# Expert order fixed after 20 sequences, expert tiles in groups of five, routing table built eight pairs at a time

## What was changed

The expert order is set after 20 sequences rather than 24, so `tail` begins four steps earlier and SHARE becomes 5 rather than 6. The pieces of the first expert move to other tails, and so do the measurements of the second. The attention loop becomes straight code, and the tile loop holds two groups of five tiles. The one-hot rows are made for eight pairs by one instruction in f16, eight pairs contiguous in the last dimension, with the token number multiplied in by an instruction of its own. The turning and folding of the output weights leaves the setup for the first attention step (the copies that go with it do too), a Silu on a dummy follows the last softmax, and the first fetches no longer wait for the whole token table.

```diff
-EARLY = 24
+EARLY = 20
 ORDER_STEP = EARLY + 3
 SHARE = EARLY * 2 * SEQ // (P * EXPERTS)
...
-RING = 32
+GROUP = 8
+RING = 4
...
-            straight(-3, 4)
-            with eng.Fori(2, (EARLY + 2) // 2) as k:
-                for u in range(2):
-                    step(*(At(k, u).plus(d) for d in (3, 2, 1, 0, -1, -2, -3)), None)
-            straight(EARLY + 2, SEQS + 3)
+            straight(-3, SEQS + 3)
...
-            of = group(0)
-            for s in range(SHARE):
-                tile(s, of, s)
-            with eng.Fori(1, EXPERTS - 2) as j:
-                of = experts(j + 1, j + 2)
+            for j in range(2):
+                of = group(j)
                 for s in range(SHARE):
-                    step(*(At(j * (SHARE // 2) + s // 2, s % 2).plus(d) for d in (-1, 0, 1, 2)), of, s)
+                    tile(SHARE * j + s, of, s)
+            with eng.Fori(1, (EXPERTS - 2) // 2) as k:
+                for g in range(2):
+                    of = experts(2 * k + g + 1, 2 * k + g + 2)
+                    for s in range(SHARE):
+                        n = SHARE * g + s
+                        step(*(At(k * SHARE + n // 2, n % 2).plus(d) for d in (-1, 0, 1, 2)), of, s)
             of = group(EXPERTS - 2)
             for s in range(SHARE):
                 tile(SHARE * (EXPERTS - 2) + s, of, s)
             first = SHARE * (EXPERTS - 1)
-            tile(first, None, 0)
-            tile(first + 1, None, 1)
-            with eng.Fori(first // 2 + 1, (TILES - 3) // 2) as k:
+            for s in range(3):
+                tile(first + s, None, s)
+            with eng.Fori((first + 3) // 2, (TILES - 3) // 2) as k:
...
-                if tail == 5:
-                    second_weights(0, early_expert[0], 1)
+                if tail == 9:
+                    second_weights(0, early_expert[0], 3)
...
-                if tail == 4:
+                if tail == 6:
                     eng.wait_ge(order_sb, 1)
                     early_expert.append(expert_at(eng, 0))
                     second_weights(0, early_expert[0], 0)
-                if tail == 5:
-                    second_weights(0, early_expert[0], 3)
-                    second_weights(0, early_expert[0], 4)
+                if tail == 7:
+                    second_weights(0, early_expert[0], 1)
+                if tail == 8:
+                    second_weights(0, early_expert[0], 2)
...
-            eng.wait_ge(tok_sb, 1)
             for u in range(2):
                 eng.wait_ge(x2_out[u], 16 * (SEQS // 2))
...
+            def turn_output_weights():
+                for m in range(KC):
+                    for c in range(KC):
+                        mm = eng.transpose(S[0][:, (m * KC + c) * P:(m * KC + c + 1) * P], wo_s[:, c, m * P:(m + 1) * P], ident[:, :])
+                mm.then_inc(r_turned, 1)
+
+            def fold_output_weights():
                 eng.wait_ge(r_flat, 2)
-                for n in range(KC + 1):
+                for n in range(KC):
                     for m in range(KC):
-                        turned_w = wo_t[:, m, n * P:(n + 1) * P] if n < KC else proj_t[:, m, :]
-                        mm = eng.matmul(PT[1][:, n * EXPERTS:(n + 1) * EXPERTS], turned_w, centred_r[:, m, :], start=(m == 0),
-                                        stop=(m == KC - 1))
+                        mm = eng.matmul(PT[1][:, n * EXPERTS:(n + 1) * EXPERTS], wo_t[:, m, n * P:(n + 1) * P], centred_r[:, m, :],
+                                        start=(m == 0), stop=(m == KC - 1))
                 mm.then_inc(r_fold, 1)
                 eng.wait_ge(r_put, 2)
                 eng.wait_ge(value_b, 1)
                 for c in range(KC):
-                    mm = eng.matmul(S[1][:, 0:WIDE], value_bias[:, c, :], wo_s[:, c, :], start=(c == 0), stop=(c == KC - 1))
+                    mm = eng.matmul(OB[:, 0:WIDE], value_bias[:, c, :], wo_s[:, c, :], start=(c == 0), stop=(c == KC - 1))
                 mm.then_inc(row_const, 1)
...
+                    if isinstance(front.i, int) and front.i == 0:
+                        turn_output_weights()
...
+                    if isinstance(front.i, int) and front.i == 0:
+                        fold_output_weights()
...
-            for c in range(PAIRS):
-                eng.wait_ge(oh_lo, c + 1)
-                eng.wait_ge(oh_hi, c + 1)
-                mm = eng.matmul(bank[4][:, (c % 2) * TILES:(c % 2 + 1) * TILES], onehot_lo[:, c % RING, :], onehot_hi[:, c % RING, 0:TILES],
-                                start=(c == 0), stop=(c == PAIRS - 1), skip_group_check=True)
+            for g in range(PAIRS // GROUP):
+                eng.wait_ge(oh_lo, g + 1)
+                eng.wait_ge(oh_token, g + 1)
+                for c in range(GROUP):
+                    n = g * GROUP + c
+                    mm = eng.matmul(bank[4][:, (n % 2) * TILES:(n % 2 + 1) * TILES], onehot_lo[g % RING][:, :, c],
+                                    onehot_token[g % RING][:, :, c], start=(n == 0), stop=(n == PAIRS - 1), skip_group_check=True)
                 mm.then_inc(tab_mm, 1)
...
-                if tail == 4:
-                    eng.wait_ge(order_sb, 1)
-                    early_expert.append(expert_at(eng, 0))
-                    scale_piece(0, early_expert[0], 0)
-                    first_part(0, early_expert[0], 0)
-                if tail == 5:
+                if tail == 9:
                     scale_piece(0, early_expert[0], 3)
                     first_part(0, early_expert[0], 3)
...
+                if tail == 5:
+                    eng.wait_ge(order_sb, 1)
+                    early_expert.append(expert_at(eng, 0))
+                    scale_piece(0, early_expert[0], 0)
+                    first_part(0, early_expert[0], 0)
+                if tail == 6:
+                    scale_piece(0, early_expert[0], 1)
+                    first_part(0, early_expert[0], 1)
+                if tail == 7:
                     scale_piece(0, early_expert[0], 2)
                     first_part(0, early_expert[0], 2)
-                if tail == 6:
+                if tail == 9:
                     scale_piece(0, early_expert[0], 5)
                     first_part(0, early_expert[0], 5)
...
+            eng.wait_ge(c_exp, SEQS)
+            eng.activation(silu_table[:, :], exp_sum, ACT.Silu).then_inc(table_in, 1)
...
-                if prep is not None and prep[2] is not None and s == PIECES - 1:
+                if prep is not None and prep[2] is not None and s == SHARE - 1:
...
-                if tail == 5:
-                    measure(early_expert[1], 0)
-                    measure(early_expert[1], 1)
-                if tail == 6:
+                if tail == 9:
                     measure(early_expert[1], 4)
+                if tail == 10:
+                    exponents_of(1)
...
-                if tail == 5:
-                    measure(early_expert[1], 2)
-                    measure(early_expert[1], 3)
-                if tail == 7:
-                    measure(early_expert[1], 5)
-                    exponents_of(1)
...
-                if tail in (0, 1, 2):
-                    measure(early_expert[0], 2 * tail)
-                    measure(early_expert[0], 2 * tail + 1)
+                    measure(early_expert[0], 0)
+                if tail == 1:
+                    measure(early_expert[0], 1)
+                    measure(early_expert[0], 2)
                 if tail == 2:
+                    measure(early_expert[0], 3)
+                    measure(early_expert[0], 4)
+                if tail == 3:
+                    measure(early_expert[0], 5)
                     exponents_of(0)
-                if tail == 3:
-                    scale_of(0, VB[:, 0:D])
                 if tail == 4:
+                    scale_of(0, FIRST_EXPONENTS)
+                if tail == 7:
                     early_expert.append(expert_at(eng, 1))
+                    measure(early_expert[1], 0)
+                if tail == 8:
+                    measure(early_expert[1], 1)
+                    measure(early_expert[1], 2)
+                    measure(early_expert[1], 3)
+                if tail == 9:
+                    measure(early_expert[1], 5)
...
-            for c in range(PAIRS):
-                if c >= RING:
-                    eng.wait_ge(tab_mm, c - RING + 1)
-                eng.tensor_scalar(onehot_lo[:, c % RING, :], iota_h[:, :], lo_f[:, c:c + 1], None, ALU.is_equal).then_inc(oh_lo, 1)
-                eng.tensor_scalar(onehot_hi[:, c % RING, 0:TILES], iota_h[:, 0:TILES], hi_f[:, c:c + 1], token_of[:, c:c + 1], ALU.is_equal,
-                                  ALU.mult).then_inc(oh_hi, 1)
-
-            scale_of(1, bank[5][:, 0:2 * P])
-            eng.wait_ge(tab_mm, PAIRS)
+            done(eng.tensor_copy(hi_h, hi_i))
+            done(eng.scalar_tensor_tensor(out=lo_h, in0=hi_h, scalar=-float(P), in1=pos_f, op0=ALU.mult, op1=ALU.add))
+
+            for g in range(PAIRS // GROUP):
```

(116 more changed lines are left out.)

## The program it belongs to

```python
h1, h2 = (ids * 31 + 7) % 16384, (ids * 131 + 13) % 16384
h = 0.5 * (weight[h1] @ proj + weight[h2] @ proj)
x = layernorm(h)
y = layernorm(x) * ln_w + ln_b
q, k, v = y @ wq, y @ wk, y @ wv                      # per head
a = softmax(causal(q @ k.T / sqrt(16))) @ v
h = h + (a @ wo + x)
t = layernorm(h)
top_w, top_idx = top_k(softmax(t @ router_w.T), 2)
h = h + sum over the two experts e of top_w * (silu(t @ gate_w[e].T) * (t @ up_w[e].T)) @ down_w[e].T
```

## Where the time went without the edit

| what | before |
|---|---|
| median of the runs | 849.39 us |
| the profiled execution, its span | 843.71 us, 841.6 us |
| TensorE matmul busy | 763.6 us (91%) |
| VectorE busy | 643.4 us (76%) |
| ScalarE busy | 552.1 us (66%) |
| GpSimd busy | 481.2 us (57%) |
| span in which the routing stage's narrow matmuls wait | about 370 to 407 us |

### Its profile

How to read it: one execution, slowest core, us unless ns; L and a number is a source line. 1 busy time by engine, 2 the same in 40 slices (tenths; PEclk the granted TensorE clock), 3 DMA queues, 4 the chain that set the end, 5 groups by cost and what they waited for, 6 DMA issues and landing times. The chain is left out here.

```text
span 841.6 us, 30729 instructions
## 1 busy us (share of the span) xinstructions
PE 763.6 (91%) x9561; PEld 645.2 (77%) x9562; DVE 643.4 (76%) x2020; ACT 552.1 (66%) x1384; POOL 481.2 (57%) x668
## 2 busy tenths in 40 slices
PE   4899999999999988835599999999999999999995
PEld 2577777777777766512599999999999999999994
DVE  2478888888888889789688897888877665665663
ACT  2377777777777866830578787786878555555552
POOL 5356666666566654430477676777767654554542
PEclk9599999999999999855799999999999999999998
DMA  4605992111111110000023222222223323223232
GB/s 115 178 15 146 273 268 77 33 42 34 31 31 31 34 32 29 27 32 1 23 43 45 49 44 44 39 48 38 49 38 52 50 42 50 44 44 50 41 47 26
DMA packets 48935, 49.19 MB, mean 58 GB/s; under 512 B 14736, under 2 KB 43408, under 8 KB 48880
## 3 DMA queue, kind: packets, MB, share of 16 engines
q0 software_dynamic: 15680, 20.80, 15.3%
q1 hardware_dynamic: 33200, 27.69, 10.9%
HBM read 30.60 MB, written 17.86 MB: 58 GB/s over the span
## 5 line engine op out<-in xcount | busy, mean ns | idle before, releaser
L893 PE MATMUL bank<-region,gu_all 128*128 128x128 f16 x4686 | 276.4, 219 | 7.0 <-DVE region L1522 3.5
L893 PEld LDWEIGHTS bank<-region,gu_all 128*128 x4686 | 266.9, 97 | 14.5 <-issue 10.5
L630 POOL DMA_INDIRECT out_hidden<-region,row_idx x71 | 118.6, 1670 | 74.5 <-DVE region L1552 42.3
L917 PE MATMUL bank<-down_all,region 128*128 x1207 | 143.3, 273 | 3.3 <-DVE region L1534 2.5
L1522 DVE SCALAR_TENSOR_TENSOR region<-bank,tile_gain,region 128x384 f32<-128x384 f32 x142 | 86.6, 616 | 61.3 <-ACT region L1139 47.2
L917 PEld LDWEIGHTS bank<-down_all,region 128*128 128x128 f16 x1207 | 114.8, 98 | 16.8 <-issue 4.5
L1136 ACT ACTIVATE region<-bank,tile_gain 128x384 f32<-128x384 f32 (+1 forms) x142 | 74.7, 526 | 79.0 <-PE bank L893 75.9
L619 POOL DMA_INDIRECT region<-normed_tokens,tok_idx x71 | 71.1, 1002 | 85.5 <-DVE tok_of L1495 32.7
L1222 DVE TENSOR_REDUCE region<-bank 128x4 f32<-128x512 f32 x128 | 85.1, 685 | 23.4 <-PE bank L729 22.2
L543 POOL DMA_INDIRECT region<-in_emb,gathered_idx x64 | 65.1, 1017 | 35.1 <-POOL gathered_idx L540 25.3
L739 PE MATMUL bank<-ident,region 128*128 128x128 f32 x512 | 81.4, 283 | 1.3 <-ACT region L1014 1.3
(11 more groups left out here) (232 smaller groups left out, 1400.3 us busy)
## 6 DMA issues: line engine op xcount, KB each, us to landing
gu_all<-in_gate_up SPq DMA_DIRECT2D x16, 352.0 KB
normed_tokens<-x_row SPq DMA_DIRECT2D x32, 129.0 KB, 2.1
gu_all<-in_gate_up SPq DMA_DIRECT2D x16, 256.0 KB
down_all<-in_down SPq DMA_DIRECT2D x8, 512.0 KB
out_hidden<-hidden SPq DMA_DIRECT2D x32, 128.0 KB, 1.9
region<-normed_tokens,tok_idx POOLq DMA_INDIRECT x71, 2.8
out_hidden<-region,row_idx POOLq DMA_INDIRECT x71, 3.9
region<-in_emb,gathered_idx POOLq DMA_INDIRECT x64, 2.5
```

The costliest lines, as they stand in the source:

```text
L630: eng.indirect_dma_start(out=out, out_offset=bass.IndirectOffsetOnAxis(ap=row_idx[:, at.u:at.u + 1], axis=0), in_=y_s[:, at.u, :], in_offs ...
L893: mm = eng.matmul(out, parts[c][w_part], xe_t[:, at.u, (x_part * KC + c) * P:(x_part * KC + c + 1) * P], start=(c == 0 and x_part + w_part ...
L917: mm = eng.matmul(bank[6][:, 0:D], h_part[:, half, c * P:(c + 1) * P], parts[c][w_part], start=(half == 0 and c == 0 and h_part is h_hi an ...
```

## Timing with the edit

The edit cost 2.0% of the run time.

The changed kernel takes 865.85 us (median of four, 864.82 to 872.33) against 849.4 us: a ratio of 1.0204, 95% interval 1.015 to 1.0257. It is slower by about 16 us.

What follows compares the result with a forecast made beforehand. VectorE's one-hot stage was taken as wholly on the path, TensorE as the experts' limit. Terms summed to -20.5 us at the fast pace, -9.5 at the slow; weighted -18 us gave 831 us, range 821 to 842.

Steps and rivals of the forecast that it cites:

- The experts: Expert stage: five tiles instead of six prepare a successor; TensorE remains the limit, counted as zero, plus or minus 3 us.
- strongest way to slower: Unrolled attention fetches code while weights load, and TensorE stalls at groups' first tiles: 24 us more, 855 us; slower 0.05.
- The routing table: Between attention and experts, VectorE's one-hot tables, 23.7 us on the path: 12 us less at the fast pace, otherwise 1.
- fast pace: One-hot instructions with two-byte operands at half the f32 price: stage 11.5 us, 12 us less; chance 0.75.
- The table load: A load of 1.28 us leaves the path; counted as 1 us less.
- The end of attention: Weight pieces spread from the last full step over earlier ones: tail 8 us shorter, receiving steps 3 us longer.
- Setup and straight code: Shorter setup gives about 1.5 us less; the attention loop without back edges 1 us less.

## Review

### Why the prediction was wrong

The change was forecast to be faster, 831 us, and is slower, 865.85 us against 849.4. Point by point:

- The experts: the step that failed. The forecast said "TensorE remains the limit there and I count zero, plus or minus 3 us". It took TensorE for the limit of the stage and did not ask how much time the last piece of a preparation had to spare. The main cause of the result is the group of five tiles: with the other parts kept and six tiles a group the kernel took 834.31 us, 31.5 us less than the whole change, and the kernel before with groups of five alone took 881.25 us, 32.9 us more than before. The sixth piece of the next expert's weights used to be finished 5 us before TensorE needed it (4.1 us in the last group); with the sixth tile gone it is finished 3 us after TensorE has run dry, at the third group start 497.92 against 494.88 us. TensorE then waits 2.2 to 4.9 us at the start of seven groups, 26.0 us, and its first tile behind each wait takes 5.3 to 6.7 us instead of 3.87 us in the widening matmuls, 13.2 us more; the granted clock just behind the third wait is 0.50, the lower of its two levels of 1.2 and 2.4 GHz, and 0.91 to 0.96 over 40 us stretches, where it was 1.00. With TensorE's wait for the sixth piece alone moved to the narrowing matmuls, where it is used, the kernel took 839.86 us, so about 26 us were due to this one wait and its clock.
- The forecast's strongest way to slower named this wait, "denser preparation stalls TensorE at each group's first tile", but paired it with late code for the straight attention and gave both 0.05. The first half happened, at more than the 24 us that both were to cost; the second did not: between 80 and 120 us, with the DMA engines 96% busy, TensorE was busy 39.09 us, before 39.07. If code was late anywhere, it was at the one turn of the longer tile loop, where two kernels without the group waits still waited 3.4 and 3.7 us; that cause is not tested.
- The routing table: right. Forecast were 12 us less at the fast pace; the one-hot instructions took 10.65 us instead of 23.75, 13.1 us less. A two-byte instruction of 568 elements took 0.45 us, an f32 one 0.75. The Trainium skill, "VectorE: DVE Perf Modes", section "Mode 2×_1P", allows two results a cycle for such operands; the trace agrees, 1024 elements in 0.68 us, where an f32 instruction takes 0.69 us for 512.
- The table load: right in kind. The forecast was 1 us less. It moved to 366.86 us, where ScalarE was idle, and no longer stands ahead of the first silu; from the first tile's widening to the second's it is 7.66 us instead of 8.93, 1.3 us less.
- The end of attention: mis-sized. The forecast had 8 us less at the end and 3 us more in the steps ahead. By the times at which the attention results of a sequence are added up, the steps from the 21st sequence to the 30th took 99.4 us instead of 95.1, 4.2 us more, and the last two 16.7 instead of 18.2, 1.5 us less; from the first matmul of the routing stage to the first one-hot it was 1 us less. So 1.7 us were lost where 5 were to be won. The pieces were moved, but the last two sequences still pass one after another through all engines, and some pieces still stand in that chain: ScalarE took 1.9 us for one ahead of a copy for which TensorE waited 1.66 us, VectorE 0.95 us for a measurement ahead of the last sum. How short the chain would be without them is not tested.
- Setup and straight code: forecast were 1.5 and 1 us less. The first sequence was added up at 54.53 us, before 54.51, so the setup's share did not show; but in three other kernels with the same setup it came at 55.8, 55.8 and 60.0 us (in the last the granted clock was 0.50 from 45 to 50 us, in the changed kernel 1.00), and one execution cannot tell 1.5 us. The straight code gave more than its 1 us: from the sixth sequence to the 21st attention gained 3.6 us, 9.6 instead of 9.8 us a step. Before, the steps took 9.4 and 10.2 us by turns, two to a turn of the loop; now nearly all take 9.6.

Up to the experts the sum was -19.5 us at the fast pace (-20.5 with the table load, which falls into the experts) and -14.3 us was measured; the experts then gave 37.1 us in the trace to the other side.

That the sixth piece is late because GpSimd's fetch stands ahead of it is only part of the story. With GpSimd taking that piece ahead of the fetch the kernel took 856.01 us, 10 us back: the piece was ready 3.3 us earlier, but collided with VectorE's scale, which delayed ScalarE and through it TensorE. In a group of five, the scale of one expert and the last piece of another come at the same time.

### What to carry to other kernels

When work that is done in the shadow of a busy engine is given fewer slots, look for the time between its last result and the first wait on it, not for the busy share: 5 us to spare in a group of 36 us meant that taking 6 us out of the group opened a wait at every turn. A wait of 4 us on TensorE cost about 6, as the matmuls behind it ran slower. And place each wait where its data is used: the piece that was late was the one needed last, and waiting for it 10 us later, where it is used, won 26 of the 31.5 us back.

### What the runs showed of the hardware

A small instruction of VectorE can be held by GpSimd until GpSimd's own instruction ends. With the low part of the last piece run beside VectorE's scale, a tensor-scalar on two elements took 2.44 us instead of 0.20, in all six groups where the two met, and ended within 0.05 us of GpSimd's instruction. The other kernels show it too. In the kernel before, a cast of 71 numbers on one partition took 1.76 us and ended 0.05 us behind a low part of 1.65 us; in the changed kernel a tensor-tensor of 24 elements took 2.01 us beside the low part (at 495.95 us) and 0.18 us without it (at 392.63 us). The Trainium skill, "SBUF — State Buffer", section "Who interferes with whom", has whichever of the two engines issues first hold a shared pair of ports, and the other block fully; the trace agrees that VectorE is held to the end, but by the recorded starts VectorE's scale was first, by 0.19 us. GpSimd's instruction is recorded with 2.21 us instead of 1.65 because its record begins inside the scatter ahead of it on GpSimd: it ends 1.67 us behind the scatter's end (493.65 us).

Weights read with a stride loaded more slowly here: where TensorE's one-hot operands lie eight elements apart, the weight load of 128x128 in f16 took 0.149 us and the 71-column matmul 0.312 us, both at half clock, beside 0.104 and 0.218 us for the contiguous ones of before, at the same clock. It stayed hidden behind VectorE's 1.34 us a group: the eight loads of a group took 0.97 us.
